# Attention block on one core: split Q and K parts and row maxima copied from SBUF to SBUF instead of over DRAM scratch

## The edit

Columns of Wq and Wk are permuted in the setup so that the projection leaves channel c of head j at partition 8 c + j. One block of `parts`, read partition by partition, then has the order of its 16 x 8 places in the stack, and a copy from SBUF to SBUF takes it there. The biases are loaded in the same order. The maxima go from `mT` into QS in the same manner. The scratch tensors and their semaphores are gone; the engine that rewrites `parts` or `mT` waits for the copies into the stacks instead. One DVE copy and one subtraction over 5120 columns become two of each (1024 permuted columns and the rest).

```diff
-CONST_LOADS = 29
+CONST_LOADS = 31
...
-                loads += const_load(bqk[:, 0, :], bq.rearrange("(k p) -> p k", p=P))
-                loads += const_load(bqk[:, 1, :], bk.rearrange("(k p) -> p k", p=P))
+                for n, b in enumerate((bq, bk)):
+                    for k in range(CH):
+                        loads += const_load(bqk[:, n, k:k + 1],
+                                            bass.AP(b.tensor, k * P, [[1, DK], [DK, HP], [1, 1]]))
...
             def maxima(pair, u, i):
 
                 wait_apart(sp, mT_evac, 2 * pair + i + 1, settled)
-                sp.dma_start(m_scr[u, i].rearrange("g h a q -> (g h) a q"), mT[0:NG * HEADS, :, :]).then_inc(m_out, 16)
-                wait_apart(sp, m_out, 16 * (2 * pair + i + 1), settled)
                 wait_apart(sp, m_in[i], 32 * pair, settled)
                 for a in range(2):
                     row = STACK + a * NG
                     sp.dma_start(QS[row:row + NG, u, :, :, i * P:(i + 1) * P].rearrange("g j k q -> g (j k) q"),
-                                 m_scr[u, i, :, :, a, :]).then_inc(m_in[i], 16)
+                                 mT[0:NG * HEADS, a, :]).then_inc(m_in[i], 16)
 
             def stacks(pair, u, n):
 
-                wait_apart(sp, part_out[n], 16 * (pair + 1), settled)
+                wait_apart(sp, qk_split, 2 * pair + n + 1, settled)
                 wait_apart(sp, ss_done, 16 * (pair - RING + 1), settled)
                 wait_apart(sp, stack_in[n], 96 * pair, settled)
                 dst = (QS, KS)[n]
                 for blk, part in enumerate((Q_PARTS, K_PARTS)[n]):
-                    row = 3 * CH * 2 * P
-                    src = bass.AP(part_scr.tensor, part_scr[u, n, 0, part, 0:1].offset,
-                                  [[row, DK], [DK * row, HP], [1, CH * 2 * P]])
                     sp.dma_start(dst[blk * DK:(blk + 1) * DK, u, :, :, :].rearrange("c j k t -> c j (k t)"),
-                                 src).then_inc(stack_in[n], 16)
+                                 parts[:, n, part, :]).then_inc(stack_in[n], 16)
...
                     for n in range(2):
-                        wait_apart(sp, qk_split, 2 * (p + 3) + n + 1, settled)
-                        sp.dma_start(part_scr[a, n].rearrange("p s t -> p (s t)"),
-                                     parts[:, n, :, :].rearrange("p s t -> p (s t)")).then_inc(part_out[n], 16)
                         stacks(p + 3, a, n)
...
             def max_evac(p, i):
                 act.wait_ge(mT_done, 2 * p + i + 1)
-                wait(act, m_out, 16 * (2 * p + i))
+                wait(act, m_in[1 - i], 32 * (p + i))
...
             def high_copy(p, n):
                 act.wait_ge(qk_evac, 2 * p + n + 1)
-                wait(act, part_out[n], 16 * p)
+                wait(act, stack_in[n], 96 * p)
...
-            setup_inc(nc.vector.tensor_copy(w_hi[:, :], stage[:, 0:5120]))
-            setup_inc(nc.vector.tensor_tensor(w_lo[:, :], stage[:, 0:5120], w_hi[:, :].bitcast(F32), ALU.subtract))
+            by_channel = view(stage[:, 0:1], [(P, 2 * CH * CH), (1, DK), (DK, HP)])
+            rest = slice(2 * CH * DIM, 5120)
+
+            def ordered(w):
+                return w[:, 0:2 * CH * DIM].rearrange("p (b c j) -> p b c j", c=DK, j=HP)
+
+            setup_inc(nc.vector.tensor_copy(ordered(w_hi), by_channel))
+            setup_inc(nc.vector.tensor_tensor(ordered(w_lo), by_channel, ordered(w_hi).bitcast(F32), ALU.subtract))
+            setup_inc(nc.vector.tensor_copy(w_hi[:, rest], stage[:, rest]))
+            setup_inc(nc.vector.tensor_tensor(w_lo[:, rest], stage[:, rest], w_hi[:, rest].bitcast(F32),
+                                              ALU.subtract))
```

More of the change, by code:

```diff
@@ L57 @@
 MOD_LOADS = 3
-CONST_LOADS = 29
+CONST_LOADS = 31
 SILU_READY = 3
 GATES_READY = 14
-WEIGHTS_READY = 17
-SETUP_V = 27
+WEIGHTS_READY = 19
+SETUP_V = 29
 SETUP_A = 22
@@ L104, in sem @@
             return ctx.enter_context(nc.semaphore(name))
-        part_scr = nc.dram_tensor("part_scr", [RING, 2, P, 3, CH * 2 * P], BF16, kind="Internal").ap()
         vseg_words = ND * HEADS * VW
         v_scr = nc.dram_tensor("v_scr", [batches * (segs + 4), ND, HEADS * VW], F32, kind="Internal").ap()
-        m_scr = nc.dram_tensor("m_scr", [RING, 2, NG, HEADS, 2, P], BF16, kind="Internal").ap()
         g_scr = nc.dram_tensor("g_scr", [batches, 3 * DIM], F32, kind="Internal").ap()
@@ L216, in adaln_block @@
         res_loaded = sem("res_loaded")
-        part_out = [sem("qpart_out"), sem("kpart_out")]
         stack_in = [sem("q_stacked"), sem("k_stacked")]
@@ L220, in adaln_block @@
         vdil_in = [sem("vdil_in0"), sem("vdil_in1")]
-        m_out = sem("m_out")
         m_in = [sem("m_in0"), sem("m_in1")]
@@ L460, in _ @@
             sp.wait_ge(v_out, 16 * pairs)
-            sp.wait_ge(m_out, 32 * pairs)
             for n in range(2):
-                sp.wait_ge(part_out[n], 16 * pairs)
+                sp.wait_ge(m_in[n], 32 * pairs)
+                sp.wait_ge(stack_in[n], 96 * pairs)
         @block.tensor
```

## The computation

```python
q = proj_chunk(Wq, bq); k = proj_chunk(Wk, bk); v = proj_chunk(Wv, bv)   # (8, 16 segments, 16 heads, 128, 16)
out = _attn(q, k, v)
kd = k[:, :, :, dil_idx, :]; vd = v[:, :, :, dil_idx, :]
for off in range(1, 3):
    for sign in (-1, 1):
        n = seg_ids + sign * off
        ...
        out = out + jnp.where(valid, _attn(q, kd[:, nc], vd[:, nc]) * w, 0.0)
return out @ Wo + bo
```

## Where the time went without the edit

| | before |
|---|---|
| time, median of 3 runs | 2810.39 us (2804.73 to 2823.27) |
| profiled execution, its own time | 2814.33 us |
| span of the profile | 2812.2 us |
| TensorE matmul busy | 2608.8 us (93%) |
| VectorE, ScalarE, GpSimd busy | 2098.9, 1659.1, 1223.4 us |
| mean granted TensorE clock, share of full speed | 0.918 |
| DMA: moved, share of 16 engines busy | 270.19 MB, 46.3% (main queue) |
| HBM read, written | 186.80, 77.95 MB |

### Profiler output for the unedited kernel

The page is one execution under the profiler, slowest core; times in us unless marked ns, Lnnn a source line. Parts: engine busy times, 40 slices in busy tenths (PEclk is TensorE's granted clock), DMA queues, the critical chain, the costliest instruction groups (busy, mean ns, idle before and its releaser), DMA issues.

```text
span 2812.2 us, 78845 instructions
## 1 busy us (share of the span) xinstructions
PE 2608.8 (93%) x25064; PEld 2319.9 (82%) x25064; DVE 2098.9 (75%) x5467; ACT 1659.1 (59%) x3575; POOL 1223.4 (44%) x1232
## 2 busy tenths in 40 slices
PE   3399999999999999999999999999999999999997
PEld 3288888888888888888888888888988888888886
DVE  3258787787877787776787878687787878778784
ACT  3256565656656565655566656566565656656653
POOL 3235444444444443444445434444443544444432
PEclk9579999998999999988999989799898999989998
DMA  5554454454454455444454445355445545435510
GB/s 115 93 93 101 93 113 95 96 108 88 103 100 97 96 103 100 94 98 88 91 114 90 104 99 100 85 110 103 94 102 99 108 93 108 96 89 109 98 51 22
DMA packets 257587, 270.19 MB, mean 96 GB/s; under 512 B 51456, under 2 KB 232328, under 8 KB 257168
## 3 DMA queue, kind: packets, MB, share of 16 engines
q1 hardware_dynamic: 257168, 264.85, 46.3%
HBM read 186.80 MB, written 77.95 MB: 94 GB/s over the span
## 4 chain that ended last, share of the span: by engine, by line
PE 42%; DMA 29%; SPq 11%; issue 9%; POOL 5%; ACT 2%; DVE 1%; POOLq 0%; ACTq 0%; DVEq 0%
DMA part_scr<-parts 14%; DMA m_scr<-mT 11%; PE ps_o L678 8%; SPq L395 8%; PE ps_d L471 6%; PE ps_d L472 5%; PE ps_d L473 5%; DMA QS<-m_scr 4%; PE ps_s L658 2%; SPq L382 2%; PE ps_o L689 2%; PE ps_m L643 2%; PE ps_s L660 2%; PE ps_m L645 2%; PE ps_o L682 2%
## 5 line engine op out<-in xcount | busy, mean ns | idle before, releaser
L1008 DVE TENSOR_REDUCE mx<-ps_m 128x16 f32<-128x512 f32 x1024 | 699.6, 684 | 113.0 <-PE ps_m L645 108.8
L807 ACT ACTIVATE probs<-ps_s 128x512 f32<-128x512 f32 x1024 | 595.3, 592 | 207.4 <-PE ps_s L660 204.1
L678 PE MATMUL ps_o<-v_blk,probs 128*128 128x68 f32 x4096 | 700.2, 291 | 1.7 <-DVE o_grp L1026 0.9
L678 PEld LDWEIGHTS ps_o<-v_blk,probs 128*128 128x128 f32 x4096 | 592.9, 205 | 2.5 <-issue 1.1
L658 PE MATMUL ps_s<-QS,KS 106*128 106x128 bf16 x2048 | 365.0, 231 | 64.4 <-DMA QS<-m_scr 64.0
L643 PE MATMUL ps_m<-KS,QS 96*128 96x128 bf16 x2048 | 361.8, 230 | 36.1 <-ACT KD L789 32.6
L645 PE MATMUL ps_m<-KD,QS 96*128 96x128 bf16 x2048 | 357.7, 228 | 0.0
L660 PE MATMUL ps_s<-QS,KD 106*128 106x128 bf16 x2048 | 357.1, 228 | 0.0
L1237 POOL TENSOR_TENSOR s_act<-s_act,wexp 128x512 f32<-128x512 f32 x128 | 133.5, 1043 | 475.5 <-DVE wexp L1091 273.6
L658 PEld LDWEIGHTS ps_s<-QS,KS 106*128 106x128 bf16 x2048 | 197.0, 103 | 167.4 <-issue 81.9
L1026 DVE TENSOR_TENSOR o_grp<-ps_o,rsum 128x320 f32<-128x320 f32 x512 | 251.6, 491 | 17.6
(11 more groups left out here) (135 smaller groups left out, 6858.4 us busy)
## 6 DMA issues: line engine op xcount, KB each, us to landing
part_scr<-parts SPq DMA_DIRECT2D x128, 384.0 KB, 4.6
QS<-part_scr SPq DMA_DIRECT2D x384, 128.0 KB, 4.4
KS<-part_scr SPq DMA_DIRECT2D x384, 128.0 KB, 4.5
gates<-g_scr SPq DMA_DIRECT2D x64, 384.0 KB, 4.2
v_dil<-v_scr SPq DMA_DIRECT2D x256, 68.0 KB
x_in<-in_L_attn_x_dram SPq DMA_DIRECT2D x64, 256.0 KB, 2.8
x_res<-in_L_attn_x_dram SPq DMA_DIRECT2D x64, 256.0 KB, 3.3
out_dram<-x_res SPq DMA_DIRECT2D x64, 256.0 KB, 2.2
```

What stands on the lines that cost most here:

```text
L678: mm = nc.tensor.matmul(bank[:, at:at + 4 * VW], pr[:, 1, :], v_blk[:, i, k * HP + j, :, :].rearrange("p g w -> p (g w)"), start=True, sto ...
L807: nc.scalar.activation(probs[:, t % PROBS, :, :, :].rearrange("p k n q -> p (k n q)"), ps_s[t % 2][:, :], ACT.Exp).then_inc(exp_done, 1)
L1008: nc.vector.tensor_reduce(mx[:, i, j, :, :].rearrange("p k s -> p (k s)"), ps_m[t % 2][:, :].rearrange("p (s n) -> p s n", n=ND), AX_X, AL ...
```

## On the chip

Run time went down by 4.7%.

| | before | after |
|---|---|---|
| time, median | 2811.46 us (4 runs) | 2680.06 us (4 runs, 2678.10 to 2684.99) |
| ratio after to before, 95% interval | | 0.9531 [0.9496, 0.9566] |
| profiled execution, its own time | 2814.33 us | 2678.10 us |
| span of the profile | 2812.2 us | 2675.3 us |
| TensorE matmul busy | 2608.8 us | 2538.4 us |

The kernel is 131 us, 4.7%, faster. The span fell by 136.9 us, and the table splits that in two: 66.5 us of idle time and 70.4 us of busy time, though TensorE does the same 25064 matmuls. The share of the clock that wasn't granted came to 0.082 x 2812.2 = 230.6 us before and 0.060 x 2675.3 = 160.5 us after: 70.1 us, about what the busy time lost.

What follows compares the result with a forecast made beforehand. The prediction took TensorE to bound the kernel. It summed 38 us of steady waits, 10 and 6 us at the start, less 2 us of setup, to 52 us saved: 2758 us, range 2725 to 2795.

Steps and rivals of the forecast that it cites:

- TensorE bounds the kernel: Whole kernel: TensorE is busy for 2608.8 of 2812.2 us and in the steady part hardly waits except for the maxima.
- its waits for the maxima would go nearly whole: TensorE between 200 and 2700 us: the 45.6 us in 38 waits for the maxima in QS go nearly whole.
- the sum: Whole kernel: 38 + 10 + 6 - 2 = 52 us saved, giving 2758 us.
- the three stops of SyncE for bounces: SyncE, each pair: stops of 3.42, 6.15 and 5.62 us go, about 15.2 of 44 us; a third hides the longest wait.
- I count 38 us: Steady waits for the maxima: 38 of 45.6 us saved, allowing for a lower granted clock and other waits behind.
- The start: Pipeline fill: 10 us saved on the 28.1 us wait for KD, 6 us on the 16.3 us wait for the maxima.
- The setup: Setup: two more strided vector operations and two more small loads cost about 2 us.
- ScalarE would pay nothing: ScalarE holds parts and mT until the stacks land, but returns most of a period after issue: priced at nothing.
- The way to a slower kernel: Slow SBUF-to-SBUF copies make TensorE wait at each of 64 pairs: about 2870 us; slower by over 1% given 0.06.

## Looking back

### Why the prediction was right in direction and far too small

The main cause of the 131 us: in the kernel before, the row maxima of the next pair, which TensorE needs for its exponentials, reached it up to 3.2 us too late in 38 of 64 pairs, because SyncE, which issues all copies in one order, stood waiting for DRAM bounces (data written to DRAM scratch and read back). TensorE idled 45.6 us for them between 200 and 2700 us, and behind 11 of these waits it ran 10 to 14 us at half clock (1.2 in place of 2.4 GHz), 133 us in all; with the maxima in time, idle time in the steady part (from the fifth pair's exponentials to the last's) fell by 48.4 us and busy time for the same matmuls by 72.6 us.

- That TensorE bounds the kernel and that its waits for the maxima would go nearly whole: right. 45.6 us in 38 waits became none. That TensorE hardly idled for anything else was not: the gap at the loop's end, 36.7 us in 13, stood in the same list. The change leaves it (35.2 us in 13), and so it didn't touch the sum.
- That the three stops of SyncE for bounces, 15.2 us in a pair's period, are far more than the lateness of at most 3.2 us: right, and it goes further than was said. With only the maxima copied directly the kernel took 2694.97 us, with only the parts copied directly 2679.66 us, against 2809.52 us before. Either was enough in the steady part.
- "I count 38 us, since TensorE's granted clock of 0.918 may fall a little when it idles less": this is the step that failed, in its sign. The clock rose to 0.940, since fewer gaps were there to be followed by half clock: 331 us at half clock in the steady part became 205 us. Half of the difference is 63 us; the term should have been some 48 + 63 = 111 us, not 38, and with the 10 us explained below 121. What shows that the clock followed the gaps: all 24 half-clock stretches in the steady part before stood behind a gap of 0.95 us or more, and in each of three other kernels that took the lateness away (only the maxima copied directly; only the parts; both bounces and all traffic kept and only the order of issue changed, 2710.44 us) the 11 behind waits for the maxima fell to 0, 0 and 2. With filler matmuls put ahead of the wait they fell only to 7, and the kernel took 2789.18 us, too near the 2809.52 us of before to settle anything alone. The Trainium skill, page "TensorE: Matmul & The Clock Gate", section "HAM oscillation — how this bites in real kernels", reckons such a loss as the throttled time multiplied by (1 - 1.2/2.4); this trace agrees within 10 us (63 us by that rule, an estimate; 72.6 us of busy time measured).
- The evidence was in the trace of before: 13 us ahead of a wait of 2.6 us held 122 matmuls at clock 1.00, 13 us behind it 78 at 0.50. The prediction took the mean of 0.918 as something that less idling could only lower, and never looked at which gaps the half-clock stretches stood behind.
- The start, 10 us for the wait for KD (the dilated keys) and 6 us for the first wait for the maxima: nearly right in sum, 14 us by which the steady part begins earlier, with some luck, as the terms missed in opposite directions. The longest wait for KD fell by 7.0 us and the first for the maxima by 8.1 us. With the parts alone on the direct way the steady part began at 279.5 us, with the maxima alone at 289, against 293 before and 279 with both, so the parts have most of it.
- The setup, priced at 2 us: it cost nothing that shows. The first copy of parts was issued at 55.3 us, before at 55.6.
- That ScalarE would pay nothing for holding `parts` and `mT` longer: right within 3.3 us, its one wait for a stack ahead of `parts`.
- The way to a slower kernel, slow copies from SBUF to SBUF: it didn't come. A stack of Q landed 4.6 us after its issue (4.4 from DRAM), one of K 6.6 us (4.5), and between 200 and 2600 us TensorE waited for no copy at all.

Of the 121 us of the steady part, 48.4 are idle time and some 63 are half clock. The other 10 us are busy time, and the traces place them behind the gaps too. A matmul behind a gap counts with its whole duration, and those behind it only with what they add, and after a wait this start comes several times over. Before, behind the wait of 2.6 us (start us, us, what):

```profile
1386.20 0.23 PE ps_s L658
1386.43 0.06 PE ps_s L660
1386.49 0.06 PE ps_s L658
1386.55 0.06 PE ps_s L660
1386.60 0.08 issue
1386.68 0.23 PE ps_m L643
```

The first dozen matmuls at full clock behind every gap of over 0.03 us add 15.0 us more in the steady part before than as many median ones of their kind would, 2.5 us after. That covers the 10 us. The reordered kernel, whose busy time in the steady part is 10 us above that of the change (2296.99 against 2286.92 us) with 208 us at half clock against 205, has 7.9 us of it, which covers about half; the rest stays open. As the ends of matmuls are modelled, these are readings of the trace and no experiment.

### What to carry to other kernels

Price a wait of TensorE by what stands behind it as well: list the gaps, lay the granted clock beside them, and add half the length of each half-clock stretch that follows a gap you remove. When one engine issues everything in order, a stop in it delays whatever comes next; here reordering two writes and two sets of reads, with no byte saved, brought 99 of 131 us. And where each of two remedies covers a lateness of 1 to 3 us, the second brings little: the two halves of this change gained 115 and 130 us alone, and 131 us together.

### What the runs showed of the hardware

- In the kernel before, 24 of TensorE's gaps, of 0.95 to 3.4 us, were followed by 10 to 17 us at half clock, which began 1.6 to 5 us after the gap did; others, of up to 2.0 us, were not. In the change the 13 gaps at the loop's end that remain (2.5 to 3.2 us each) all have such a stretch behind them, 205 us in sum, so by estimate (half of that) they cost about 100 us more than the 35.2 us that the list of waits shows.
- A matmul's listed duration isn't its price in a row of them: three matmuls of 128 x 512 f32 in a row last 0.40 us each by the trace (median) and start 0.23 to 0.31 us apart, and 144 of them added about 29 us by estimate, 0.2 us each.
- Taking 61% off what was read from and written to HBM (264.75 to 103.27 MB, 94 to 39 GB/s) left the share of time in which the DMA engines were busy where it was: 46.3% of 16 engines at 264.85 MB, 46.7% at 209.26 MB. Issuing one copy from `parts` took SyncE 0.61 us, one from DRAM 0.43 us.
